# Moving the floor of the edge weights between ScalarE, GpSimd and VectorE in a stack of graph attention layers

**Profiler page.** How to read it: one execution, slowest core, us unless ns; L and a number is a source line. 1 busy time by engine, 2 the same in 40 slices (tenths; PEclk the granted TensorE clock), 3 DMA queues, 4 the chain that set the end, 5 groups by cost and what they waited for, 6 DMA issues and landing times. The chain is left out here.

```text
span 5435.4 us, 69240 instructions
## 1 busy us (share of the span) xinstructions
PE 4963.4 (91%) x25376; PEld 2573.4 (47%) x25376; DVE 3831.8 (70%) x5526; ACT 2536.2 (47%) x3040; POOL 2579.6 (47%) x1331
## 2 busy tenths in 40 slices
PE   6999999999999998999999999788879999999997
PEld 3454545545453534444444444377744444444443
DVE  6857575757575634788777887577757787878775
ACT  3535454444536352455554555355624444444443
POOL 2425352433425261454544545400036777767786
PEclk8999999999999997999999999899979999999998
DMA  5223231322223213242332333133342333323230
GB/s 140 72 71 89 58 96 43 96 64 80 79 61 93 58 34 98 55 104 81 101 85 74 102 83 93 62 120 112 102 113 66 88 81 89 104 58 98 73 101 30
DMA packets 353177, 449.60 MB, mean 83 GB/s; under 512 B 63986, under 2 KB 228210, under 8 KB 352842
## 3 DMA queue, kind: packets, MB, share of 16 engines
q1 hardware_dynamic: 352842, 445.17, 29.7%
HBM read 222.89 MB, written 68.52 MB: 54 GB/s over the span
## 5 line engine op out<-in xcount | busy, mean ns | idle before, releaser
L1450 POOL TENSOR_TENSOR L_probs<-L_probs,L_edge_t 128x1024 f32<-128x1024 f32 x768 | 1855.8, 2419 | 1830.2 <-ACT L_probs L1020 1826.1
L1190 DVE TENSOR_REDUCE L_max_part<-L_small 128x1 f32<-128x512 f32 x2928 | 1904.4, 685 | 543.5 <-PE L_small L719 476.9
L719 PE MATMUL L_small<-L_k_stack,L_q_stack 96*128 96x512 f32 (+1 forms) x2928 | 1357.7, 507 | 37.8 <-DVE L_max_part L1190 20.9
L1020 ACT ACTIVATE L_probs<-L_big 128x1024 f32<-128x1024 f32 x768 | 787.1, 1025 | 1165.0 <-PE L_big L751 1160.8
L1237 DVE TENSOR_TENSOR L_probs<-L_big,L_edge_t 128x1024 f32<-128x1024 f32 x768 | 937.5, 1221 | 439.7 <-ACT L_big L1020 397.0
L751 PE MATMUL L_big<-L_q_stack,L_k_stack 98*128 98x512 f32 (+1 forms) x3072 | 979.3, 428 | 167.6 <-DVE L_probs L1237 64.5
L719 PEld LDWEIGHTS L_small<-L_k_stack,L_q_stack 96*128 96x128 f32 (+1 forms) x2928 | 525.6, 189 | 820.3 <-DVE L_max_part L1190 404.8
L767 PE MATMUL L_pv<-L_probs,L_v 128*32 128x512 f32 x6144 | 840.1, 619 | 3.2 <-POOL L_probs L1450 3.2
L773 PE MATMUL L_rowsum<-L_probs,ones 128*32 128x512 f32 x6144 | 821.2, 607 | 0.0
L1020 ACT ACTIVATE L_big<-L_big 128x1024 f32<-128x1024 f32 x768 | 781.4, 1017 | 48.2 <-PE L_big L751 47.2
L751 PEld LDWEIGHTS L_big<-L_q_stack,L_k_stack 98*128 98x128 f32 (+1 forms) x3072 | 543.7, 194 | 492.7 <-DVE L_probs L1237 149.6
(11 more groups left out here) (135 smaller groups left out, 4562.1 us busy)
## 6 DMA issues: line engine op xcount, KB each, us to landing
L_edge_t<-adj_turned SPq DMA_DIRECT2D x256, 256.0 KB, 5.9
L_q_stack<-L_split_hi SPq DMA_DIRECT2D x384, 128.0 KB, 2.5
L_k_stack<-L_split_hi SPq DMA_DIRECT2D x384, 128.0 KB, 2.4
L_adj<-in_adj SPq DMA_DIRECT2D x128, 256.0 KB, 3.0
adj_turned<-L_edge_t SPq DMA_DIRECT2D x128, 256.0 KB, 2.1
L_adj<-in_adj SPq DMA_DIRECT2D x64, 512.0 KB, 3.5
L_q_stack<-L_split_lo SPq DMA_DIRECT2D x192, 128.0 KB, 2.4
L_k_stack<-L_split_lo SPq DMA_DIRECT2D x192, 128.0 KB, 2.4
```

What stands on the lines that cost most here:

```text
L719: pe.matmul(tile[:, :], qs[g][0:k_max, c // HC, h, c % HC * P:(c % HC + 1) * P], ks[g][0:k_max, h, mh * HALF:(mh + 1) * HALF], start=True, ...
L1020: act.activation(out, tile[:, :], ACT.Exp).then_inc(exp_done, 1)
L1190: dve.tensor_reduce(max_part[i][:, row, mh:mh + 1], tile[:, :], AX.X, ALU.max).then_inc(max_taken, 1)
L1450: pool.tensor_tensor(pr, pr, et[:, mc, None, nh * HALF:(nh + 1) * HALF].to_broadcast([P, 2, HALF]), ALU.mult).then_inc(probs_ready[0], 1)
```

**Old kernel.**

| what | value |
| --- | --- |
| time, median of 3 | 5426.79 us (5420.39 to 5437.25) |
| the profiled execution: time, span | 5437.25 us, 5435.4 us |
| busy: TensorE, its weight loads | 4963.4 us (91%), 2573.4 us (47%) |
| busy: VectorE | 3831.8 us (70%) |
| busy: ScalarE | 2536.2 us (47%) |
| busy: GpSimd | 2579.6 us (47%) |
| first and last floor of L1 (start) | 2140.6 us, 3379.5 us |
| first and last floor of L3 (start) | 4013.8 us, 5295.2 us |

**Reference program.**

```python
# L1
scores = jnp.einsum('bihd,bjhd->bhij', Q, K) / jnp.sqrt(jnp.float32(hd))
scores = scores + (soul_bias + jnp.log(adjacency + EPS))[:, None, :, :]     # EPS = 1e-9
attn = jax.nn.softmax(scores, axis=-1)
# L3
logits = jnp.einsum('bhqd,bhkd->bhqk', q, k) / np.sqrt(DK)
logits = logits + jnp.log(jnp.clip(adj, ADJ_MIN, None))[:, None, :, :]      # ADJ_MIN = 1e-8
attn = jax.nn.softmax(logits, axis=-1)
```

**Change tried.** In L1 the floor moves from ScalarE to GpSimd and becomes an addition of a column broadcast over 512 elements. In L3 it moves from GpSimd to VectorE, with the same operation (maximum with a constant). On GpSimd a floor follows the step's weighing, on VectorE it follows the step's weighing and maxima; the floors of the first graph's first half still stand ahead of the first step. The loads are unchanged.

```diff
@@ ScalarE @@
-            def edge_floor(b, nh, job):
-
-                act.wait_ge(adj_loaded[nh * NC + job], (b + 1) * DMA)
-                tile = et[:, job, nh * HALF:(nh + 1) * HALF]
-                act.activation(tile, tile, ACT.Identity, bias=adj_floor[:, :]).then_inc(et_ready, 1)
-
@@ ScalarE, phase @@
                     exps(b, g, s)
-                    if is_l1:
-                        for db, nh, job in edge_jobs(g, s, last):
-                            edge_floor(b + db, nh, job)
@@ ScalarE, ahead of the first step @@
-            for job in range(NC if is_l1 else 0):
-                edge_floor(0, 0, job)
@@ VectorE @@
             def edge_factor(b, nh, job):
                 n = et_no(b, nh, job)
                 tile = et[:, job, nh * HALF:(nh + 1) * HALF]
+                if is_l3:
+                    dve.wait_ge(adj_loaded[nh * NC + job], (b + 1) * DMA)
+                    dve.tensor_scalar(tile, tile, 1e-8, None, ALU.max).then_inc(et_ready, 1)
+                    return
@@ VectorE, phase @@
+                    if is_l3:
+                        for db, nh, job in edge_jobs(g, s, last):
+                            edge_factor(b + db, nh, job)
@@ VectorE, ahead of the first step @@
-            if is_l0:
-                edge_factor(0, 0, NC - 1)
+            for i in range(NC - 1 if is_l0 else 0, 0 if is_l1 else NC):
+                edge_factor(0, 0, i)
@@ GpSimd @@
                 pool.wait_ge(adj_loaded[nh * NC + job], (b + 1) * DMA)
                 tile = et[:, job, nh * HALF:(nh + 1) * HALF]
-                pool.tensor_scalar(tile, tile, 1e-8, None, ALU.max).then_inc(et_ready, 1)
+                pool.tensor_tensor(tile, tile, adj_floor[:, :].to_broadcast([P, HALF]), ALU.add
+                                   ).then_inc(et_ready, 1)
@@ GpSimd, phase @@
                     weigh(b, g, s)
-                    if is_l3:
+                    if is_l1:
                         for db, nh, job in edge_jobs(g, s, last):
                             edge_floor(b + db, nh, job)
```

More of the change, by code:

```diff
@@ L1285, in phase @@
                         for db, nh, j in edge_jobs(g, s - 1, last):
+                            edge_factor(b + db, nh, j)
+                    if is_l3:
+                        for db, nh, j in edge_jobs(g, s, last):
                             edge_factor(b + db, nh, j)
```

**Estimate beforehand.** The prediction took TensorE to bound L1 and L3. It counted nothing for L1 but a few us, and summed +12 (VectorE floors) - 8 (splits) + 3 (first floors) to about +7 us: 5434 us, range 5412 to 5460.

**Effect.** The edit cost 0.59% of the run time.

The changed kernel took 5458.9 us, median of 4 (5451.34 to 5470.6), beside 5423.59 us for the kernel before, median of 4: a ratio of 1.0059, 95% interval 1.004 to 1.008, or some 32 us (the ratio goes by the means; the medians lie 35 us apart). The profiled execution spans 5459.7 us, 24 us more than that of before.

The account below looks back on a forecast made before the run.

Parts of the forecast that it names:

- That TensorE bounds L1 and L3, with VectorE next in L3: L1 and L3: TensorE is busy 305 of 320 us in one stretch of each; VectorE is busiest in L3.
- That L1 neither gains nor loses more than a few us: L1: ScalarE's lost 0.71 us floor frees no TensorE wait; GpSimd's 3.7 us fits a 4.16 us step.
- That the floor on VectorE costs 12 us in L3: L3, 76 floors in steps with four maxima: about 0.23 us is free; likeliest cost 12 us, a third of 34.
- The bound of 34 us for that term: L3's upper limit for floors on VectorE: (0.68 - 0.23) x 76 = 34 us, from the nearest 128x512 VectorE row.
- 8 us for the floors: L3: by the skill's doubled rate for one-source fp32 within SBUF, floors cost about 0.1 us a step, or 8 us.
- That taking the floor off GpSimd returns 8 us on the splits of L3: L3: 28 splits average 2.01 us against 1.20 undisturbed; a third of these 23 us may return, about 8.
- That the eight floors ahead of the first step add 3 us: Ahead of L3's first step: the eight floors there add some 3 us.
- The way to the other side: L3: GpSimd's backlog (71% busy) delays the attended product more than waits show; relief wins, about 5408 us; faster 0.2.

**Why the time came out at the slower end.**

**The main cause.** The change costs some 32 us (a ratio of 1.0059; medians 5458.9 and 5423.6 us), and nearly all of it is made in L3, where the floor of the adjacency, an in-place maximum with a constant over 128x512 elements, moved from GpSimd to VectorE: that half alone cost 28.6 us (5455.1 for 5426.5), the half in L1 alone 2.8 us (5428.6 for 5425.8). It is not VectorE's added work. A VectorE floor takes 0.41 us when GpSimd is idle; when GpSimd is in the middle of an operation on SBUF, VectorE waits until that ends, and the floor mostly takes 1.3 to 1.8 us. That happens in four places of each inner graph in L3, where GpSimd adds a bias of 128x1024 (2.4 us) in what is otherwise its idle time, and in all four VectorE has four maxima to reduce beside, which TensorE waits for. With those additions cut to 128x16 the floors in these places took 0.41 us, and the same move of the floor cost 5.3 us in place of 28.6 (5427.3 against 5422.0 us, both with the cut). So some 23 of 29 us are the collisions, with an error of several us, as twice the standard error of the small difference is 5.6 us; the profiles put 19.5 of the 25.4 us that L3 grew by into the steps around these four places.

The Trainium skill, "SBUF — State Buffer" (SBUF: two separate sides), says that VectorE and GpSimd share a pair of ports under an exclusive lock, taken for a whole instruction, and that a VectorE operation takes part in it when it has two inputs in SBUF or runs in a mode with two ports. The traces agree: the floor that started at 4404.46 us ended at 4406.02, 0.28 us behind the end of GpSimd's addition, and the maxima and VectorE's weighing, which read PSUM (the weighing 1.20 to 1.23 us in all of L3), were not lengthened beside GpSimd. Nor was the small reciprocal of 128x16, though it reads and writes SBUF alone: 0.23 to 0.24 us in 15 starts inside a GpSimd operation.

**That TensorE bounds L1 and L3, with VectorE next in L3.** Right. TensorE's weight loads for the maxima waited 129.0 us for VectorE's reductions in 4080 to 5300 us of before and 170.9 us in 4080 to 5320 of after. Its idle time ahead of these loads for which the profile shows no releaser fell in return, from 110.4 to 77.4 us. These are the rows of the waits for VectorE, before and then after:

```profile
PEld L_small L719 <- DVE L_max_part L1190: 129.0, 284, 1.7
```

```profile
PEld L_small L719 <- DVE L_max_part L1183: 170.9, 347, 1.7
```

**That L1 neither gains nor loses more than a few us.** Right, for the stated reason. ScalarE's relief freed nothing, GpSimd's new floor took 1.04 us where 1.3 was assumed, and VectorE's splits of the second phase, which have two inputs in SBUF, met the busier GpSimd: 1.6 and 2.0 us for 1.20. With only this half the kernel was 1.0011 of before.

**That the floor on VectorE costs 12 us in L3, by the amount by which it exceeds the free time of a full step.** This is the step that failed, in size and in kind. The estimate priced the floor evenly over the 76 steps with four maxima, as work that exceeds 0.23 us of free time. The work itself is 0.41 us, from which that estimate would make (0.41 - 0.23) x 76 = 14 us, and it was absorbed: steps 2 and 3 of the first phase, with four maxima and a floor, are 4.17 and 4.16 us long, as before. The free time was larger than the sum of durations says, since neighbouring records overlap: from the start of such a floor to that of the next instruction it is 0.33 us (4400.29 to 4400.62). What it left out is the wait for GpSimd, up to 1.7 us a floor in the four places, which makes some 23 of the 28.6 us. It had the sign of it at hand, since it used the splits' 2.01 us for 1.20 as disturbed by GpSimd, but it applied that only to the splits and not to the new operation. The bound of 34 us for that term held the measured 28.6 by accident of size.

The Trainium skill, "VectorE: DVE Perf Modes" (Mode 2×_2P), says that a one-source fp32 operation within SBUF reads through both of VectorE's ports and runs at twice the rate. The measured 0.41 us, beside 0.68 us for the 128x512 copies out of PSUM, agrees in direction. The prediction worked out 8 us for the floors by it, and in steps 2 and 3 they cost nothing; what the floors cost is the wait for GpSimd. No run here tells whether it is the use of both ports or something else about this operation that makes it wait.

**That taking the floor off GpSimd returns 8 us on the splits of L3.** Wrong: the 28 splits (VectorE's subtractions of 128x1024 with both inputs in SBUF, 1.20 us undisturbed) took 56.2 us before and 54.3 after. The mean of 2.01 us hid two kinds. In the first phase the splits took 2.41 and 3.28 us before and stayed there, since what disturbs them is GpSimd's scale and shift of the layer norm, not the floor. The two engines before, VectorE first:

```profile
4456.66 2.41 DVE L1230 TENSOR_TENSOR L_split_lo<-L_split_lo,L_split_hi 128x1024 fp32r<-128x1024 f32 x1
4458.99 0.24 DVE L1245 RECIPROCAL L_recip_col<-L_sums_col 128x16 f32<-128x16 f32 x1
4461.42 3.28 DVE L1230 TENSOR_TENSOR L_split_lo<-L_split_lo,L_split_hi 128x1024 fp32r<-128x1024 f32 x1
```

```profile
4455.59 2.40 POOL L1494 TENSOR_TENSOR L_residual<-L_residual,L_gamma_bc 128x1024 f32<-128x1024 f32 x1
4457.94 3.35 POOL L1450 TENSOR_TENSOR L_probs<-L_probs,L_edge_t 128x1024 f32<-128x1024 f32 x1
4461.25 2.37 POOL L1498 TENSOR_TENSOR L_residual<-L_residual,L_beta_bc 128x1024 f32<-128x1024 f32 x1
```

In the second phase, where the floor did disturb them, one split fell from 1.62 to 1.21 us, 0.4 us a graph.

**That the eight floors ahead of the first step add 3 us.** Not seen: from the first load of L3's weights to its first weighing on GpSimd it is 77.3 us before (3963.9 to 4041.2) and 77.8 after (3961.4 to 4039.2), and to its first weighing on VectorE 78.8 and 80.1.

**The way to the other side, a GpSimd backlog that delays TensorE, with the time at 5408 us.** It did not hold. The backlog is real, 6.25 us of GpSimd work in a step of 4.16 us, but the result is due two steps later; with the two bias additions cut short, 67 us of GpSimd's work, the kernel before was 0.9991 of itself (0.9981 to 1.0001).

The time, 5458.9 us, came out 25 us above the forecast 5434, just within the range of 5412 to 5460, because the range was drawn to the bound of 0.68 us a floor; the mechanism that filled it was another, and that the time fell inside is luck. Open is the rest of some 5 us in L3 that remains with the additions cut: in the profiles it comes from one step without a floor, 7.6 us for 5.3 in three graphs, at whose start TensorE's granted clock was 0.50. The profiles do not show whether the floors bring that on.

**What to carry to other kernels.**

Before an operation is moved to VectorE beside a busy GpSimd, ask whether it reads PSUM or has only operands in SBUF. In L3 the kind that reads PSUM was never lengthened, and two of the second kind were, the maximum with a constant and the subtraction of two tiles, by up to a GpSimd instruction's length on top of their own (a small reciprocal was not). So look at what GpSimd runs at the very time of each issue, step by step and not on the average. GpSimd work that costs nothing by itself, because nobody waits for it, becomes costly when it stands in the way of an engine that is waited for. A group's mean far above its shortest time is the sign: split it by place before reckoning with it.

**What was unexpected of the hardware.**

- A VectorE maximum with a constant, 128x512 fp32 within SBUF, takes 0.40 to 0.42 us undisturbed, against 1.49 us on GpSimd and 0.71 us for the addition on ScalarE.
- The same instruction takes up to 2.11 us beside GpSimd in the changed kernel (2.58 with the half in L3 alone), and three issued back to back took 4.34 us, as the second and the third each waited for a GpSimd instruction.
- GpSimd's addition of a broadcast column over 128x512 takes 1.04 us, where its product of two full 128x512 tiles takes 1.28 us.
- Where three floors issued back to back held up TensorE for 2.4 us, its granted clock was 0.50 (1.2 GHz) soon after, from 4406 to 4410 us, and eight products of the row sum took 1.93 us for 1.04.
